# A selective-scan layer between two FFNs: scans dealt out by a table, convolution taps on TensorE, delta*u on GpSimd

## Chip, cores and metric

The kernel runs on one core of a Trainium2 chip. The metric is the device time of one execution in microseconds. Engines are named as in the profile: PE is TensorE (PEld its weight loads), DVE is VectorE, ACT is ScalarE, POOL is GpSimd, and SP issues DMA transfers.

## What is computed

The input x has 1024 tokens (2 sequences of 512) of 512 values. Three residual layers follow each other, each ahead with a layer norm of its own:

```
x = x + 0.5 * FFN(layernorm(x))
x = x + Mamba(layernorm(x))
x = x + 0.5 * FFN(layernorm(x))        # the same FFN weights again

FFN(x)   = (silu(x Wg^T) * (x Wu^T)) Wd^T          # Wg, Wu, Wd from int4 values and scales, 1792 wide
Mamba(x) : u, gate = split(x W_in^T)               # 1024 channels each
           u = silu(causal_conv(u, 4 taps per channel) + conv_b)
           dt, B, C = split(u Wx^T)                # 32, 16, 16; each RMS-normed, times a weight
           delta = softplus(dt Wdt^T + dt_bias)
           state = exp(delta * A) * state + (delta * u) * B     # per channel 16 states, over time
           y = (sum over states of state * C) + u * D
           return (y * silu(gate)) W_out^T
```

## The kernel before

Tokens go in four chunks of 256 (two per sequence); a state crosses from chunk 0 to 1 and from 2 to 3. Channels go in 8 tiles of 128, FFN columns in 14 tiles of 128. Each chunk has four kinds of stages: FFN of layer 1 (`(1, c)`), Mamba up to delta (`("m", c)`), the gate and output products (`("g", c)`), and FFN of layer 2 (`(2, c)`). The sixteen stages run in one fixed order, which `schedule` (L59) writes out; every engine walks through the same order with its own instructions.

The scans of a chunk are no stage of their own. They run beside the matmuls of later stages. A chunk has four passes of four states each. A pass walks through four pairs of channel tiles (`jj`), and in each pair through two halves `h` of two states. One such half needs:

- on POOL `weigh` (L366, the product of delta*u with B into `wbuf`, for two tiles by two states) and `add_up` (L376, two sums, L380 and L387, into y);
- on ACT `decay` (L513): four exponentials into PSUM (`dA`), two per channel tile;
- on DVE `scan` (L731): four scans along time into PSUM (`st`), and `times_c` (L751): two products with C into `zbuf`. For chunks 0 and 2 the last state is also copied to `carry`.

The buffers give the coupling. `wbuf` holds two halves, so a `weigh` waits for the scans two halves back; `dA` holds one half, so exponentials wait for the scan before; `zbuf` holds two halves. `schedule` names for each stage which passes run beside it: two passes (16 halves) in most FFN stages, one (8 halves) in each Mamba stage of chunks 1 and 2 and in each of the first three gate stages, none in the Mamba stage of chunk 3. FFN (1,1) runs only one pass, in its second part. `half` (L852) puts a half's scans around the two DVE steps of an FFN tile, `a_part` (L837) and `h_part` (L842).

In a Mamba stage PE makes a channel tile's u (L1164) into `acc`, ACT copies it to SBUF behind three columns of history (`conv_in`, L601) and makes the first tap (`tap_0`), DVE adds the three other taps (`tap`, L919), ACT takes the tanh (`conv_tanh`), DVE finishes `silu` (L931), and PE multiplies by Wx (L1171). Then come the squares (L967), the RMS norm with a power on POOL (L467), the transposes, the Wdt products (L1183) and eight softplus on ACT (L659). Delta*u is one DVE instruction for all eight tiles (`delta_u`, L985), inside the next FFN stage, and ACT's scaling of u by D (`y_init`, L661) comes ahead of it. The B and C rows go through a buffer in HBM and come back broadcast to all partitions; SP issues these loads (`load_bc`, L293). The layer norm's power is made on POOL for 128 tokens at a time (`norm_rstd`, L357). For most stages norm and normalisation are made in the stage before (`prepare`).

Weights of the FFNs are unpacked once in the first stage and then stay in SBUF. The Mamba and gate weights are streamed in slices of 256 KB through four buffers (`load_slices`, L277).

## Time and profile before

| what | us |
|---|---|
| median of 3 runs | 1033.77 (1033.36 to 1035.15) |
| the profiled execution's own time | 1035.52 |
| its span, first to last instruction | 1033.8 |
| busy PE | 798.0 |
| busy PE weight loads | 553.4 |
| busy DVE | 785.5 |
| busy ACT | 404.6 |
| busy POOL | 666.9 |

The mean granted clock of TensorE is 0.866 of its full 2.4 GHz. Busy times are of the whole span: the first 90 us unpack weights, and the last 100 us have no scans. Matmuls are pipelined, so their durations overlap; the starts tell the pace. In a timeline row the bracket at the end is the engine's idle time ahead of it and what ended it.

### The profile page before, as it was taken

Reading aid. Unit: us, or ns where it says so; the run is one execution under the profiler, and the core shown is the slowest. Engines: PE = TensorE matmul, PEld = TensorE weight load, DVE = VectorE, ACT = ScalarE, POOL = GpSimd, SP = SyncE. Lnnn points to the kernel's source line nnn. Section 1 sums busy time; section 2 is a strip of 40 time slices with the busy share of each in tenths; the row PEclk is TensorE's granted clock in tenths of the full one; section 3 lists DMA queues with packets and bytes.
Section 4 is the critical chain, followed back from the end, with each engine's and each line's share of the span. In section 5 each row is a group of like instructions: output and inputs, shape, how many; then the busy total and the mean of one; then the engine's idle time right before and its main releaser. Section 6 shows DMA issues by size and latency. Waiting matters only on the chain.

```text
span 1033.8 us, 12731 instructions
## 1 busy us (share of the span) xinstructions
PE 798.0 (77%) x4104; PEld 553.4 (54%) x4104; DVE 785.5 (76%) x1550; ACT 404.6 (39%) x979; POOL 666.9 (65%) x466
## 2 busy tenths in 40 slices
PE   3897799663498866627995969947989768989798
PEld 2665667352365543415663546626656535656565
DVE  6762717959999789898996999847899899982212
ACT  3222524344455433536543444325644334531100
POOL 2210106947599979558998989961779999990000
PEclk9998789976599978765998989968799898999899
DMA  9982210110101123101003321002110331004000
GB/s 307 330 265 87 87 66 2 41 61 21 42 1 42 51 74 121 62 21 42 9 34 102 113 72 42 1 0 83 42 42 1 123 105 38 2 1 142 1 1 21
DMA packets 40866, 69.63 MB, mean 67 GB/s; under 512 B 4032, under 2 KB 18624, under 8 KB 40800
## 3 DMA queue, kind: packets, MB, share of 16 engines
q1 hardware_dynamic: 40800, 68.82, 21.0%
q8 instruction: 32, 0.52, 0.2%
q14 instruction: 34, 0.28, 0.1%
HBM read 66.58 MB, written 2.23 MB: 67 GB/s over the span
## 4 chain that ended last, share of the span: by engine, by line
POOL 27%; PE 20%; DVE 13%; issue 12%; ACT 3%; DVEq 0%; POOLq 0%; ACTq 0%
POOL scanbuf L371 9%; POOL y L387 8%; POOL scanbuf L380 8%; PE gu L1093 6%; DVE st L748 6%; PE acc L1107 4%; PE gu L1195 3%; PE acc L1164 2%; PE gu L1066 2%; DVE u L935 2%; DVE scanbuf L763 1%; DVE hT_f L928 1%; PE acc L1201 1%; ACT dA L525 1%; PE acc L1183 1%
## 5 line engine op out<-in xcount | busy, mean ns | idle before, releaser
L371 POOL TENSOR_TENSOR scanbuf<-u,scanbuf 128x1024 f32<-128x1024 f32 x128 | 302.8, 2366 | 120.9 <-DVE st L748 76.4
L525 ACT ACTIVATE dA<-delta,a_sb 128x256 f32<-128x256 f32 x512 | 217.1, 468 | 114.1 <-DVE st L748 114.0
L1107 PE MATMUL acc<-wd,hT_f 128*128 128x512 f32 x448 | 221.2, 621 | 27.3 <-DVE hT_f L849 27.3
L748 DVE TENSOR_TENSOR_SCAN st<-dA,carry,scanbuf 128x256 f32<-128x256 f32 x256 | 176.8, 738 | 19.9 <-POOL scanbuf L371 7.7
L1093 PE MATMUL gu<-xT_f,wg 128*128 128x256 f16 x1344 | 177.9, 286 | 17.0 <-POOL wu L455 7.1
L1093 PEld LDWEIGHTS gu<-xT_f,wg 128*128 128x128 f16 x1344 | 136.5, 102 | 94.4 <-issue 70.2
L748 DVE TENSOR_TENSOR_SCAN st<-dA,scanbuf 128x256 f32<-128x256 f32 x256 | 161.4, 680 | 22.0 <-POOL y L387 7.1
L1093 PE MATMUL gu<-xT_f,wu 128*128 128x256 f16 x1344 | 175.0, 283 | 0.0
L387 POOL TENSOR_TENSOR y<-y,scanbuf 128x512 f32<-128x512 f32 x128 | 166.7, 1302 | 11.1
L763 DVE TENSOR_TENSOR scanbuf<-st,scanbuf 128x512 f32<-128x512 f32 x256 | 168.5, 676 | 1.1
L380 POOL TENSOR_TENSOR scanbuf<-scanbuf 128x512 f32<-128x512 f32 x128 | 163.6, 1278 | 1.0 <-DVE scanbuf L763 1.0
L550 ACT ACTIVATE tbuf<-gu 128x256 f32<-128x256 f32 x112 | 42.9, 383 | 276.5 <-PE gu L1093 266.6
L1093 PEld LDWEIGHTS gu<-xT_f,wu 128*128 128x128 f16 x1344 | 136.7, 102 | 20.6
L1107 PEld LDWEIGHTS acc<-wd,hT_f 128*128 128x128 f32 x448 | 79.8, 197 | 97.2 <-issue 70.4
L840 DVE SCALAR_TENSOR_TENSOR tbuf<-tbuf,gu 128x256 f32<-128x256 f32 x112 | 46.0, 410 | 78.6 <-ACT tbuf L550 78.6
L1066 PE MATMUL gu<-ident,xn 128*128 128x128 f32 x128 | 28.7, 399 | 84.4 <-ACT xn L489 72.8
L361 POOL TENSOR_TENSOR ln<-ln,neghalf 128x1 f32<-128x1 f32 x32 | 17.1, 552 | 117.7 <-DVE ln L716 117.7
L1195 PE MATMUL gu<-xT_f,stream 128*128 128x256 f32 x256 | 66.6, 417 | 29.6 <-DVE y L1007 28.9
L1164 PE MATMUL acc<-xT_f,stream 128*128 128x256 f32 x256 | 70.6, 442 | 19.3 <-ACT hist L612 16.0
L1195 PEld LDWEIGHTS gu<-xT_f,stream 128*128 128x128 f32 x256 | 53.1, 211 | 46.8 <-issue 36.8
L1164 PEld LDWEIGHTS acc<-xT_f,stream 128*128 128x128 f32 x256 | 57.0, 227 | 31.6 <-issue 16.9
L1066 PEld LDWEIGHTS gu<-ident,xn 128*128 128x128 f32 x128 | 23.0, 207 | 94.5 <-issue 79.5
(76 smaller groups left out, 672.9 us busy)
## 6 DMA issues: line engine op xcount, KB each, us to landing
stream<-in_wstream SPq DMA_DIRECT2D x96, 256.0 KB, 2.6
scanbuf<-bc_scratch SPq DMA_DIRECT2D x32, 512.0 KB, 4.6
scanbuf<-in_gate_q SPq DMA_DIRECT2D x6, 512.0 KB, 5.7
scanbuf<-in_gate_s SPq DMA_DIRECT2D x6, 512.0 KB, 6.9
scanbuf<-in_up_q SPq DMA_DIRECT2D x6, 512.0 KB, 7.1
scanbuf<-in_up_s SPq DMA_DIRECT2D x6, 512.0 KB, 8.7
y<-in_down_q SPq DMA_DIRECT2D x12, 256.0 KB, 4.1
y<-in_down_s SPq DMA_DIRECT2D x12, 256.0 KB, 5.2
```

The costliest lines, as they stand in the source:

```text
L371: nc.gpsimd.tensor_tensor(wbuf[:, 2 * h:2 * h + 2, :, :], u2[:, c % 2, bass.ds(2 * jj, 2), :].unsqueeze(2).to_broadcast([P, 2, QN, T]), bc ...
L380: nc.gpsimd.tensor_tensor(zbuf[:, h, 0, :, :], zbuf[:, h, 0, :, :], zbuf[:, h, 1, :, :], ALU.add).then_inc(zz_s[h], 1)
L387: nc.gpsimd.tensor_tensor(yj, yj, zbuf[:, h, 0, :, :], ALU.add).then_inc(sum_s, 1)
L525: ins = nc.scalar.activation(dA[k % 2][:, i, :], tile(delta2[:, c % 2, :, :], j), ACT.Exp, scale=a_sb[:, p, bass.ds(j, 1), a:a + 1].rearra ...
L748: ins = nc.vector.tensor_tensor_scan(st[k % 2][:, i, :], dA[k % 2][:, i, :], wbuf[:, k, i, :], init, ALU.mult, ALU.add)
L763: nc.vector.tensor_tensor(zbuf[:, k // 2, :, k % 2, :], st[k % 2][:, :, :], bcr[:, p % 2, 1, cs:cs + QN, :], ALU.mult).then_inc(z_s, 1)
L840: nc.vector.scalar_tensor_tensor(tbuf[:, s, :], tbuf[:, s, :], 1.0, gu[s][:, 0, :], ALU.add, ALU.mult).then_inc(a_s, 1)
L1066: ins = nc.tensor.transpose(tp[tt][:, k * P:(k + 1) * P], xn[:, tt, k * P:(k + 1) * P], ident[:])
L1093: ins = nc.tensor.matmul(gu[s][:, which, :], w[:, a, k, bass.ds(it * 256 + s * P, P)], xT16[:, b, k, :], start=(k == 0 and a == b), stop=( ...
L1107: ins = nc.tensor.matmul(acc[tt][:, :], hT[:, s, tt * P:(tt + 1) * P], tile(wd, it * 2 + s), start=starts, stop=ends)
L1164: ins = nc.tensor.matmul(wi[j % 2][0], w[:, k * P:(k + 1) * P], xT[:, k, :], start=(k == 0), stop=(k == KH - 1))
L1195: ins = nc.tensor.matmul(gu[j % 2][:, 0, :], w[:, k * P:(k + 1) * P], xT[:, k, :], start=(k == 0), stop=(k == KH - 1))
```

## The change

- `schedule`'s list of passes is replaced by a table `PLAN`. A "duo" is one half as above (two tiles by two states, 128 in all, 32 per chunk). For each stage the table gives how many duos come ahead of its loop, how many in each of its tiles, and for Mamba stages how many behind. Every engine takes the next duo in order, wherever the table says so.
- `times_c` makes one product for both tiles of a duo (`st` is one PSUM tensor of two banks now), with one copy to `carry`.
- For chunks 1 to 3 the convolution is made on PE: ACT makes 32 diagonal 128x128 matrices of the tap weights in the first stage (`make_taps`), SP stores them in HBM and streams them like weights, one slice of four taps per channel tile; PE multiplies them with the four shifted views of u into PSUM. ACT adds the bias and takes the tanh, DVE finishes `silu`. Chunk 0 keeps the taps on DVE.
- delta*u is four POOL products per chunk, each of two channel tiles, issued as soon as two softplus (and y's first values) are there. `y_init` moves into the Mamba stage. Factors of 0.5 move into the norm weights and into the constants.
- The squares of the RMS norm are made by ACT from PSUM, and for chunks 1 to 3 the norm reads PSUM too.
- The B/C loads are issued by ACT, behind the exponentials after which their buffer becomes free. The layer norm's power and product on POOL are one instruction for 256 tokens. The stages (1,3), (2,0), (2,1), (1,1), (1,2) and the gate stages are prepared in the stage before; Mamba stages and FFN (2,2) are not.

The table, the order of slices on PE and the scans' PSUM tensor:

```diff
+PLAN = {
+    (1, 1): (0, [0, 1, 1, 1, 1, 1, 1, 1, 1, 1, 1, 1, 1, 1]),
+    ("m", 1): (1, [2, 1, 1, 1, 1, 1, 1, 1], [1, 1]),
+    (1, 2): (1, [1, 1, 1, 1, 1, 1, 1, 1, 1, 1, 1, 1, 0, 0]),
+    ("g", 0): (1, [0, 1, 1, 1, 1, 1, 0, 0]),
+    ("m", 2): (1, [2, 1, 1, 1, 1, 1, 1, 1], [1, 1]),
+    (2, 0): (1, [1, 1, 1, 1, 1, 1, 1, 1, 1, 1, 1, 1, 1, 0]),
+    ("g", 1): (1, [0, 1, 1, 1, 1, 1, 0, 0]),
+    (1, 3): (2, [1, 1, 1, 1, 1, 1, 1, 1, 1, 1, 1, 1, 1, 1]),
+    ("m", 3): (1, [1, 0, 1, 0, 1, 0, 0, 0], [0, 0]),
+    (2, 1): (0, [0, 1, 1, 1, 1, 1, 1, 1, 1, 1, 1, 1, 1, 1]),
+    ("g", 2): (1, [0, 1, 1, 1, 1, 1, 0, 0]),
+    (2, 2): (1, [1, 1, 1, 1, 1, 1, 1, 1, 1, 1, 1, 1, 0, 0]),
+}
...
+TAPPED = [("in", 0)] + [w for j in range(1, DT) for w in (("in", j), ("taps", j - 1))] + [("taps", DT - 1)]
...
-        st = [ps(f"st{s}", [P, QN, T]) for s in range(2)]
+        st = ctx.enter_context(nc.psum_tensor("st", [P, 2, QN, T], F32))
```

POOL's part of a duo:

```diff
+            def duos(n):
+
+                for _ in range(n):
+                    weigh_up_to(summed[0] + 3)
+                    add_up()
```

POOL's delta*u:

```diff
+            def delta_u(c, jj):
+                g.wait_ge(mx_s, DT * c + 2 * jj + 2)
+                g.wait_ge(yi_s, DT * c + 2 * jj + 2)
+                u = u2[:, c % 2, 2 * jj:2 * jj + 2, :]
+                nc.gpsimd.tensor_tensor(u, u, delta2[:, c % 2, 2 * jj:2 * jj + 2, :], ALU.mult).then_inc(du_s, 1)
```

POOL in an FFN stage (the branch `head` is that of (1,1) and (2,1)):

```diff
+                if OPENS.get(stage) == "head":
+                    opened[0] += 1
+                    delta_u(TAIL[stage], 0)
+                    weigh_up_to(summed[0] + 2)
+                    for jj in range(1, TURNS):
+                        delta_u(TAIL[stage], jj)
+                duos(before)
+                for n in range(IT):
+                    duos(tiles[n])
+                    if n == 0 and nxt:
+                        norm_rstd(nxt)
+                    if OPENS.get(stage) == "tiles" and n < TURNS:
+                        delta_u(TAIL[stage], n)
```

ACT in the first stage:

```diff
+            def make_taps(j):
+                for k in range(K):
+                    ins = nc.scalar.activation(diag[j // TURNS][:, j % TURNS, k * P:(k + 1) * P], ident[:], ACT.Copy, scale=convw_sb[:, j, k:k + 1])
+                ins.then_inc(diag_s, 1)
```

ACT in the Mamba stages of chunks 1 to 3:

```diff
+                    for j in range(DT + 1):
+                        if j < DT:
+                            conv_in(j)
+                            duos(tiles[j])
+                        if j == NORM_AT + 2:
+                            normed(nxt)
+                        if j:
+                            conv_out(j - 1)
+                        if j >= 3:
+                            y_init(j - 3)
```

DVE in the Mamba stages of chunks 1 to 3:

```diff
+                if by_pe(c):
+                    for j in range(DT):
+                        duos(tiles[j])
+                        silu(j, gu[j % 2][:, 1, :])
+                        if j == NORM_AT:
+                            norm(nxt)
```

DVE's product with C:

```diff
-                nc.vector.tensor_tensor(zbuf[:, k // 2, :, k % 2, :], st[k % 2][:, :, :], bcr[:, p % 2, 1, cs:cs + QN, :], ALU.mult).then_inc(z_s, 1)
+                nc.vector.tensor_tensor(zbuf[:, h, :, :, :].rearrange("p n s t -> p s n t"), st[:, :, :, :],
+                                        bcr[:, p % 2, 1, QN * h:QN * h + QN, :].unsqueeze(1).to_broadcast([P, 2, QN, T]),
+                                        ALU.mult).then_inc(z_s, 1)
```

PE, the four taps of a channel tile:

```diff
+                            w = slice_in(("m", c), n)
+                            pe.wait_ge(ur_s, DT * c + j + 1)
+                            if j >= 2:
+                                pe.wait_ge(us_s, DT * c + j - 1)
+                            for k in range(K):
+                                ins = nc.tensor.matmul(gu[j % 2][:, 0, :], w[:, k * P:(k + 1) * P], ur[:, j % 2, k:k + T], start=(k == 0), stop=(k == K - 1))
```

## Rows read from the trace of the kernel before

**Rows 1.** Page, part 1: engine, busy us (share of span), instructions.
```profile
PE 798.0 (77%) x4104; PEld 553.4 (54%) x4104; DVE 785.5 (76%) x1550; ACT 404.6 (39%) x979; POOL 666.9 (65%) x466
```

**Rows 2.** Page, part 4: the chain, share of the span by engine.
```profile
POOL 27%; PE 20%; DVE 13%; issue 12%; ACT 3%; DVEq 0%; POOLq 0%; ACTq 0%
```

**Rows 3.** Groups by line and form: busy us, mean ns, idle before.
```profile
L380 POOL TENSOR_TENSOR scanbuf<-scanbuf 128x512 f32<-128x512 f32 x128 | 163.6, 1278 | 1.0 <-DVE scanbuf L763 1.0
...
L361 POOL TENSOR_TENSOR ln<-ln,neghalf 128x1 f32<-128x1 f32 x32 | 17.1, 552 | 117.7 <-DVE ln L716 117.7
...
L989 DVE SCALAR_TENSOR_TENSOR u<-delta,u 128x2048 f32<-128x2048 f32 x4 | 10.3, 2576 | 0.8 <-ACT y L665 0.8
```

**Rows 4.** Waits: engine, line, releaser, us in total, times, longest.
```profile
ACT dA L525 <- DVE st L748: 114.0, 82, 6.7
...
POOL scanbuf L371 <- DVE st L748: 76.4, 25, 11.0
...
POOL scanbuf L371 <- DVE u L989: 44.4, 2, 39.5
```

**Rows 5.** Timeline of POOL in FFN (1,2): start us, us, what.
```profile
304.27 2.36 POOL L371 TENSOR_TENSOR scanbuf<-u,scanbuf 128x1024 f32<-128x1024 f32 x1
...
309.17 2.35 POOL L371 TENSOR_TENSOR scanbuf<-u,scanbuf 128x1024 f32<-128x1024 f32 x1
```

**Rows 6.** Timeline of DVE in the same stage, two tiles.
```profile
303.70 0.41 DVE L840 SCALAR_TENSOR_TENSOR tbuf<-tbuf,gu 128x256 f32<-128x256 f32 x1
...
308.03 0.41 DVE L840 SCALAR_TENSOR_TENSOR tbuf<-tbuf,gu 128x256 f32<-128x256 f32 x1
```

**Rows 7.** Windows: us, busy us by engine, granted clock, DMA share, GB/s.
```profile
162.00:926.00 764.00, 571.88 (x2883) 394.00 (x2880) 672.69 (x1340) 339.35 (x843) 637.25 (x431) 0.85 0.15 47
...
96.00:120.00 24.00, 20.77 (x96) 18.21 (x96) 14.68 (x36) 11.87 (x41) 0.00 (x0) 0.86 0.29 89
...
424.00:440.00 16.00, 6.57 (x24) 5.43 (x25) 15.96 (x22) 6.01 (x18) 10.31 (x7) 0.68 0.09 24
```

**Rows 8.** Timeline of chunk 2's Mamba stage.
```profile
433.12 0.87 ACT L525 ACTIVATE dA<-delta,a_sb 128x256 f32<-128x256 f32 x2 [2.59 <-DVE st L748]
...
433.73 2.67 DVE L748 TENSOR_TENSOR_SCAN st<-dA,carry,scanbuf 128x256 f32<-128x256 f32 x4
...
434.75 5.58 PE L1164 MATMUL acc<-xT_f,stream 128*128 128x256 f32 x16 [7.52 <-ACT hist L612]
...
436.31 1.27 DVE L763 TENSOR_TENSOR scanbuf<-st,scanbuf 128x512 f32<-128x512 f32 x2
...
437.50 3.38 DVE L935 SCALAR_TENSOR_TENSOR u<-u,hT_f 128x256 f32<-128x256 f32 x2
```

**Rows 9.** Timeline: softplus of chunk 0, and the first weigh.
```profile
127.69 0.84 ACT L659 ACTIVATE delta<-acc,dtb_sb 128x256 f32<-128x256 f32 x2 [0.86 <-PE acc L1183]
...
162.62 4.67 POOL L371 TENSOR_TENSOR scanbuf<-u,scanbuf 128x1024 f32<-128x1024 f32 x2 [39.49 <-DVE u L989]
```

**Rows 10.** Groups by line: ACT, copy of u and tanh of the convolution.
```profile
L611 ACT ACTIVATE ur<-acc 128x256 f32<-128x256 f32 x16 | 6.2, 385 | 0.5
...
L626 ACT ACTIVATE u<-tbuf 128x256 f32<-128x256 f32 x16 | 5.8, 417 | 0.0
```

**Rows 11.** Chain in order of time, last gate stage: start, us, what.
```profile
930.71 6.96 PE gu L1195 x32
```

**Rows 12.** Timeline of PE: chunk 3's Mamba, FFN (2,1), last gate stage.
```profile
690.50 1.94 PE L1066 MATMUL gu<-ident,xn 128*128 128x128 f32 x8 [9.26 <-ACT xn L489]
...
729.83 1.46 PE L1093 MATMUL gu<-xT_f,wg 128*128 128x256 f16 x6
...
926.21 1.56 PE L1066 MATMUL gu<-ident,xn 128*128 128x128 f32 x8 [2.89 <-DVE hT_f L849]
```

**Rows 13.** Page, part 6: DMA issues, KB each, median us to landing.
```profile
scanbuf<-bc_scratch SPq DMA_DIRECT2D x32, 512.0 KB, 4.6
```

**Rows 14.** Timeline of POOL: its last sum.
```profile
930.86 1.28 POOL L387 TENSOR_TENSOR y<-y,scanbuf 128x512 f32<-128x512 f32 x1
```

More of the change, by code:

```diff
@@ new lines, with place @@
+OPENS = {stage: "head" if STARTS[stage] == PER_CHUNK * c else "tiles" for stage, c in TAIL.items()}
+for stage in STAGES:
+    if stage[0] == "g":
+        assert STARTS[stage] >= PER_CHUNK * (stage[1] + 1)
+    if OPENS.get(stage) == "tiles":
+        assert STARTS[stage] + PLAN[stage][0] + sum(PLAN[stage][1][:TURNS]) <= PER_CHUNK * TAIL[stage]
+    if OPENS.get(stage) == "head":
+        assert PLAN[stage][0] == 0 and PLAN[stage][1][0] == 0
+def place(d):
+    c, q = divmod(d, PER_CHUNK)
+    p, q = divmod(q, PER_PASS)
+    return c, p, q // 2, q % 2
@@ L124, in carried @@
 def carried(c):
-    return 4 * CHUNK_TURNS * sum(1 for b in range(c) if (b + 1) % PER_BATCH)
+    return PER_CHUNK * sum(1 for b in range(c) if (b + 1) % PER_BATCH)
 def first(*values):
@@ L444, in ffn @@
+            def ffn(layer, c, nxt):
+                stage = layer, c
+                before, tiles = PLAN[stage]
+                if stage not in PREPARED:
+                    norm_rstd(stage)
+                if stage == STAGES[0]:
                     up_low(0, 0)
@@ L467, in mamba, with out @@
                 nc.gpsimd.tensor_tensor(rms[:], ms[:], neghalf[:, :].rearrange("p (a b) -> p a b", a=3), ALU.pow).then_inc(rms_s, 1)
-                finish(pas)
-            def out(c, pas, nxt):
+                for n in behind:
+                    duos(n)
+            def out(c, nxt):
+                before, tiles = PLAN["g", c]
                 if ("g", c) not in PREPARED:
                     norm_rstd(("g", c))
-                rest(("g", c))
-                run_pass(pas, True)
-                prepare(nxt)
+                duos(before)
+                for n in range(DT):
+                    duos(tiles[n])
+                    if n == 0 and nxt:
+                        norm_rstd(nxt)
             schedule(ffn, mamba, out)
@@ L534, in gate_up_high, with duos @@
+            def duos(n):
+                for _ in range(n):
+                    decay()
             def gate_up_high(i, n, b):
@@ L800, in multiply, with parts, duos @@
+            begun = [0]
+            def parts(n):
+                for _ in range(n):
+                    d, part = divmod(begun[0], 3)
+                    begun[0] += 1
+                    if part == 2:
+                        times_c(d)
+                    else:
+                        scan(d, part)
+            def duos(n):
+                parts(3 * n)
             def multiply(half, b):
@@ L969, in mamba @@
+                    for s in range(2):
+                        silu(DT - 2 + s, conv_a[1][:, s, :])
+                    norm(nxt)
+                dve.wait_ge(sq_s, TT + c)
                 nc.vector.tensor_reduce(gsum, ssq.rearrange("p a (g e) -> p a g e", e=N), AX_X, ALU.add).then_inc(gsum_s, 1)
```

811 lines of the change are left out of this document (358 added, 453 removed).

## The prediction

> **What bounds the kernel now.** I read the busy table of the page first. GpSimd (POOL) is busy 666.9 us and VectorE (DVE) 785.5 us of a span of 1033.8 us [rows 1], and neither share says which one sets the time. The chain of waits does: its largest share by engine is POOL, 27% [rows 2]. A "duo" below is what one call of weigh serves: two channel tiles by two states, thus one `weigh` (L371) and two sums (L380, L387) on POOL, four scans and the two products with C on DVE, four exponentials on ScalarE (ACT). There are 128 duos. The timeline inside an FFN stage shows POOL's beat: two weighs start 304.27 and 309.17, so 4.90 us a duo with POOL never idle [rows 5]. On DVE, one FFN tile with its duo starts 4.33 us after the one before [rows 6]. So in an FFN stage POOL has the longer beat by 0.57 us, and 128 duos cannot take less than 128 x 4.90 = 627 us of POOL from the first weigh on.
>
> POOL does not run at that beat all the time. The first weigh starts at 162.62 [rows 9] and the transposes of the last gate stage, which end the part with scans, start at 926.21 [rows 12]: 764 us, in which POOL is busy 637 [rows 7]. So 127 us of POOL are idle there. The waits name them: 76.4 us for scans on DVE (L748) and 44.4 us for delta*u (L989) [rows 4], 39.5 of the latter ahead of the first weigh [rows 9]. The scans are late in the Mamba stages. The timeline of the third of them (chunk 2) shows why: DVE, never idle, goes through taps and `silu` (two silus take 3.38 us, and next to them lie scans and products), while PE waits 7.52 us for the next tile [rows 8]. What follows 926.21 is 107.6 us of the last gate stage and the last FFN, without scans.
>
> **The change part by part.** I add up POOL's work and idle from the first weigh to the last sum, and then the tail, against the profiled execution: span 1033.8, time 1035.52. The median of the runs shown, 1033.77, lies 1.75 below the latter and equals the span, so a predicted span is taken as the predicted median.
>
> Start. Today the first weigh waits for all of delta*u at 162.62. In the new code delta*u of a pair goes on POOL as soon as two softplus are done; the first pair of softplus starts at 127.69 now [rows 9]. Four scalings of y come ahead of the next stage's normalisation on ACT: 4 x 0.42 = 1.7 by the nearest ACT row [rows 10], with the squares some 2.4 in all. But the loads of the first B and C rows now leave from ACT's queue behind the eighth softplus, near 136, and land 4.6 us after issue [rows 13]; so the first weigh is at 142, 20.6 earlier. (Ends: 134, were the load early, and 148.)
>
> Work on POOL. 128 duos x 4.90 = 627. delta*u: 16 instructions of 512 columns like L380's 1.28 [rows 3] = 20.5; DVE loses 4 x 2.58 for it [rows 3]. The layer-norm powers become one of two columns instead of two of one: 11 stages at some 0.9, an estimate from L361's 0.55 for one column [rows 3], and three powers of the RMS norm at over 1: 14. Sum 661.
>
> The rows price this move at twice: 1.28 us for 512 columns on POOL against 2.58 / 4 = 0.64 on DVE [rows 3], and it goes onto the engine with the longer beat, though the wait of 39.5 ahead of the first weigh speaks for it [rows 9]. The Trainium skill, GPSIMD Engine Reference, section 4.1 (Engine selection), puts an elementwise product of two tiles on VectorE, since GpSimd is about twice as slow there. By that rule alone the move is a loss of the 20.5 and the time without it would be near 972; by the rows of the wait it returns as much at the start.
>
> DVE. Taps go from DVE in chunks 1 to 3 (72 of 96 instructions), squares too; the two products of a duo become one of twice the width. Two take 1.27 together [rows 8]; one of 1024 columns should lie between 1.1 and 1.3. Nothing of this counts by itself, as POOL has the longer beat; it counts because it takes the DVE queue in the Mamba stages off the path. If it were slower by 0.6 us a duo, DVE would pass POOL's beat.
>
> Mamba stages with scans (chunks 1 and 2). One channel tile now needs: on PE the projection, 6.96 / 4 = 1.74 us at full clock [rows 11], the four tap products, of the same shape and count, 1.74, and the Wx products, an eighth of the columns, 0.2 to 0.5: 4.0. On ACT the copy 0.39 [rows 10] with two copies of three columns, 0.7 together by estimate, four exponentials 2 x 0.87 [rows 8], bias and tanh 0.39 + 0.42 and the scaling of y, also 0.42 [rows 10]: 3.7. On DVE four scans 2.67 [rows 8], the product 1.2, and silu 0.41, as its second operand lies in PSUM now like that of L840 [rows 6]: 4.3. On POOL 4.90. The closed loop is: scans 2.67, then exponentials of the second half 0.87, bias and tanh 0.85, silu 0.41: 4.8, with semaphores 5.0. So the tile takes 5.0 and POOL is almost full. Both stages carry 12 duos (8 before), and POOL loses only the ends. A handover between stages passes the update of x, its statistics, the power, the normalisation and the transposes in turn, by my estimate 8 us and up, of which a duo that POOL still has covers 4.9: I take 6 and 11 us for these two stages, one with a duo more ahead of it.
>
> FFN and gate stages. They carry 13, 13, 14, 16, 13, 13 duos (before 8, 16, 16, 16, 16, 16) and 6 each (8 before), at POOL's beat. The last tiles of an FFN that have no duo take at least 4.3 each all the same [rows 6], and POOL runs dry beside them: two tiles, 8 idle before gate stage 0; one, 5 before stage 1; none, 3 before stage 2; and by the handover 5 at the head of FFN (1,3) and 6 at that of (2,2), whose norm is not prepared.
>
> The last Mamba stage (chunk 3). It had no scans and took from the transposes at 690.50 to the FFN's first product at 729.83, 39.3 [rows 12]. Now it has 4 duos, and the tap products lie on its path: 39.3 + 8 x 1.74 = 53, then some 10 until the eighth softplus is done and chunk 3's rows have landed (4.6 [rows 13]). That is 63 until the next weigh with 25 of POOL's work (4 duos and the small ones), so 38 idle. This is the one place where the change costs time, some 14.
>
> Idle together 6 + 8 + 11 + 5 + 5 + 38 + 3 + 6 = 82. POOL ends at 142 + 661 + 82 = 885. Today the last sum ends at 932.1 [rows 14], 6 us behind the transposes at 926.21; the last duo now belongs to tile 11 of 14, and the two tiles behind it make up for that. The transposes are at 885, and the tail of 107.6 is untouched: 992.6.
>
> Other edits I cost at nothing: 32 diagonal products on ACT (0.3 each, estimate from half of L611's width [rows 10]) and 2 MB stored lie beside the weight staging, in which ACT waits; without cover they are 9 us. The 48 slices instead of 24 in chunks 1 to 3 come through SP, two per 5 us. The 32 B/C loads on ACT's queue cost it issue slots; ACT has 1.1 us spare a tile.
>
> **The rivals.**
> (a) PE at its lower clock. In the Mamba stage of chunk 2 the granted clock is 0.68, PE 6.57 us busy of 16 [rows 7]: 64% of the time at 1.2 GHz and the rest at 2.4. If the taps run there too, a tile costs PE 2 x 4.0 = 8.0: 16 tiles x 3.0 + 8 x 4.0 = 80 us, 1072. It decides in the loop over channel tiles, and the gain of 41 is gone once half of the 24 tiles run so. Against it: chunk 0's stage, PE 20.77 busy of 24, has 0.86 [rows 7], and with taps PE has 4.0 us of work in a tile of 5.0. The Trainium skill, TensorE: Matmul & The Clock Gate, part 1, has the slow clock as the default that activity releases; by that, the taps would bring their own clock along, and (a) would not come; no row here has this loop.
> (b) The loop of a tile doesn't overlap: scans, product, exponentials, bias, tanh, silu one after another are 2.67 + 1.2 + 0.87 + 0.85 + 0.41 = 6.0. 16 tiles and 8 tiles of gate stages at 1.0 more: 1016. For it: ACT waited for scans 82 times, 114.0 us in all [rows 4]; against: the FFN loop has the same crossing and keeps its beat [rows 6].
> (c) Tighter: POOL idles at chunk 3's stage alone (45 us): 142 + 661 + 45 + 107.6 = 955. For: the counts per stage match POOL's beat; against: each stage ends in a handover as above.
> (d) It does not do what it says: the Mamba stages stay as long as now, because ACT and DVE, in order, block each other across the stage's end; the 20 us of start and the 20 of delta*u cancel: 1030 to 1036.
>
> **How the numbers follow.** Forecast (975 to 1010) 0.47, (c) 0.17, (b) with 1010 to 1030 0.20, (a) 0.12, (d) 0.04. The likeliest is 992. The range 950 to 1032 leaves out (a) and a little below. What counts as no change is within 0.2%, 2 us. Faster 0.47 + 0.17 + 0.20 = 0.84; (d) is split, so same 0.03 and slower 0.13.
>
> **What would show it.** Right: POOL busy some 670 to 680, its idle between first weigh and last sum near 80; first weigh near 142; tap products at 1.74 a tile; a granted clock over 0.8 in the loops of chunks 1 and 2; chunk 3's Mamba stage 10 to 15 us longer. Wrong: DVE or ACT named as releaser of L371's successor by more than 100 us, PE's taps over 3 us a tile, a duo's beat over 5.1 us in FFN stages, or the weight staging ending later than now.

## The result, and the profile after

The changed kernel takes 1016.69 us (median of 4 runs, 1014.49 to 1020.3), the kernel before 1034.31 beside it (4 runs, 1033.36 to 1035.15): a ratio of 0.983, interval 0.980 to 0.986. It became 17.6 us faster. I had forecast a gain of 42 us; less than half of it came. The profiled execution took 1014.49 with a span of 1012.7, so it is the quickest of the four, whose others took 1 to 6 us more, and its rows account for a gain of 21.1 us in span.

The page of the kernel after, parts 1 and 2 (engine, busy us, share; then POOL's busy tenths in 40 slices), to be read beside [rows 1]:

```profile
PE 834.4 (82%) x4296; PEld 579.1 (57%) x4296; DVE 705.4 (70%) x1298; ACT 417.7 (41%) x1010; POOL 674.7 (67%) x450
...
POOL 3210049979979986796999959974399986970000
```

DVE lost 80 us of work, PE gained 36 and POOL 8. The digits of POOL show what the sum of the prediction was about: nines, with a dip wherever a stage hands over to the next.

The groups by line of the kernel after, POOL (as [rows 3]), and its wait for scans (as [rows 4]):

```profile
L401 POOL TENSOR_TENSOR scanbuf<-u,scanbuf 128x1024 f32<-128x1024 f32 x128 | 301.5, 2356 | 75.2 <-DVE st L813 57.7 <-DMA scanbuf<-bc_scratch 17.3
...
L438 POOL TENSOR_TENSOR u<-u,delta 128x512 f32<-128x512 f32 x16 | 20.1, 1272 | 12.1 <-ACT delta L734 12.1
```
```profile
POOL scanbuf L401 <- DVE st L813: 57.7, 18, 10.3
```

POOL's wait for scans fell from 76.4 to 57.7 us only [rows 4], though the taps have left DVE. The wait for delta*u of 44.4 has gone; 17.3 for the B/C loads and 12.1 for the softplus took its place.

The timeline of the kernel after: POOL's first weigh, a beat of POOL in FFN (2,2), its last sum, and the transposes of the last gate stage on PE (as [rows 5, 9, 12, 14]; start us, us, what):

```profile
141.05 4.67 POOL L401 TENSOR_TENSOR scanbuf<-u,scanbuf 128x1024 f32<-128x1024 f32 x2 [9.33 <-DMA scanbuf<-bc_scratch]
...
865.39 2.36 POOL L401 TENSOR_TENSOR scanbuf<-u,scanbuf 128x1024 f32<-128x1024 f32 x1
...
870.28 2.35 POOL L401 TENSOR_TENSOR scanbuf<-u,scanbuf 128x1024 f32<-128x1024 f32 x1
...
903.92 1.26 POOL L419 TENSOR_TENSOR y<-y,scanbuf 128x512 f32<-128x512 f32 x1
...
907.59 1.04 PE L1058 MATMUL gu<-ident,xn 128*128 128x128 f32 x8
```

The first weigh starts at 141.05 (forecast 142), a duo takes 4.89 us (4.90), the last sum ends at 905.18 (885). Between first weigh and last sum lie 764.1 us. POOL's gaps over 0.1 us there add up to 105 us, so its work is 659 (661). What is off is the idle time: 105 for 82, and with it the last sum came 20 us late.

From the starts of the transposes on PE, which open every stage, the stages compare as follows (before, after, difference in us): FFN (1,1) 87.1, 91.1, +4.0; Mamba of chunk 1 64.0, 53.7, -10.3; FFN (1,2) 80.5, 88.1, +7.6; gate 0 52.5, 44.0, -8.5; Mamba of chunk 2 64.7, 53.7, -11.0; FFN (2,0) 80.8, 88.9, +8.1; gate 1 51.6, 43.9, -7.7; FFN (1,3) 86.7, 85.5, -1.1; Mamba of chunk 3 29.3, 38.3, +9.0; FFN (2,1) 83.8, 81.3, -2.5; gate 2 47.0, 46.1, -0.9; FFN (2,2) 75.6, 68.9, -6.7; the rest 107.6, 105.1, -2.5; chunk 0's Mamba +1.4. So the two Mamba stages with scans and the three gates gave 38 us; three FFN stages and chunk 3's Mamba stage took back 29, and the other places gave 11.

**Where the 20 us lie.** POOL's gaps by place, measured (forecast): Mamba of chunk 1 and the head of the FFN behind it 14.7 (6); end of that FFN 3.4 (8); from gate 0 to the head of FFN (2,0) 21.8 (11); before gate 1 1.2 (5); head of FFN (1,3) 10.3 (5); chunk 3's Mamba stage 37.9 (38); before gate 2 0 (3); from gate 2 to the tiles of FFN (2,2) 12.7 (6). (These are the 25 gaps over 0.6 us, 102 in all.) All of the excess is at heads of stages: the four handovers there took 59.5 us, not 28, while the three ends of FFN stages took 4.6, not 16. The timeline of the kernel after at the head of chunk 1's Mamba stage shows why:

```profile
217.73 3.78 PE L1154 MATMUL acc<-xT_f,stream 128*128 128x256 f32 x8 [0.69 <-ACT xT_f L529]
...
221.63 0.20 ACT L642 ACTIVATE ur<-hist 128x3 f32<-128x3 f32 x1 [3.95 <-PE acc L1154]
...
222.20 1.67 ACT L558 ACTIVATE dA<-delta,a_sb 128x256 f32<-128x256 f32 x4
...
223.21 2.44 DVE L813 TENSOR_TENSOR_SCAN st<-dA,scanbuf 128x256 f32<-128x256 f32 x4 [10.28 <-ACT dA L558]
...
225.79 2.36 POOL L401 TENSOR_TENSOR scanbuf<-u,scanbuf 128x1024 f32<-128x1024 f32 x1 [6.88 <-DVE st L813]
```

Read it from below. POOL waits 6.88 us for scans, DVE waits 10.28 for exponentials, and these start at 222.20 only. Their inputs had long been there; but in ACT's queue they stand behind the copy of the first projected tile (L642), for which ACT itself waits 3.95 us for PE. The wait table names DVE as POOL's releaser; the cause is two engines further, in ScalarE's order. ACT's wait is as long as PE's first projection, 3.78 us. That projection runs at the lower clock, 1.2 GHz: over the window 215.10 to 225.60 the granted clock is 0.50. Inside the loop, at 231.93, a projection of the same tile size takes 1.99 us.

### The profile page after: what moved, and what is told of

It reads as the page before. It is cut to its first block and busy times, and to the rows that moved or that the text cites. A ratio compares the mean times of both kernels' runs of the same rounds, so it can differ in the third digit from the quotient of the medians.

```text
span 1012.7 us, 12711 instructions
## 1 busy us (share of the span) xinstructions
PE 834.4 (82%) x4296; PEld 579.1 (57%) x4296; DVE 705.4 (70%) x1298; ACT 417.7 (41%) x1010; POOL 674.7 (67%) x450
## 5 line engine op out<-in xcount | busy, mean ns | idle before, releaser
L401 POOL TENSOR_TENSOR scanbuf<-u,scanbuf 128x1024 f32<-128x1024 f32 x128 | 301.5, 2356 | 75.2 <-DVE st L813 57.7
L558 ACT ACTIVATE dA<-delta,a_sb 128x256 f32<-128x256 f32 x512 | 221.3, 468 | 227.0 <-DVE st L813 226.8
L813 DVE TENSOR_TENSOR_SCAN st<-dA,carry,scanbuf 128x256 f32<-128x256 f32 x256 | 176.6, 741 | 28.0 <-ACT dA L558 14.8
L1085 PE MATMUL gu<-xT_f,wg 128*128 128x256 f16 x1344 | 177.1, 285 | 21.8 <-DVE xT_f L790 8.1
L813 DVE TENSOR_TENSOR_SCAN st<-dA,scanbuf 128x256 f32<-128x256 f32 x256 | 160.7, 680 | 49.1 <-ACT dA L558 30.2
L1085 PE MATMUL gu<-xT_f,wu 128*128 128x256 f16 x1344 | 171.5, 279 | 0.0
L419 POOL TENSOR_TENSOR y<-y,scanbuf 128x512 f32<-128x512 f32 x128 | 162.4, 1269 | 10.9
L412 POOL TENSOR_TENSOR scanbuf<-scanbuf 128x512 f32<-128x512 f32 x128 | 162.3, 1268 | 11.1 <-DVE scanbuf L825 11.1
L825 DVE TENSOR_TENSOR scanbuf<-st,scanbuf 128x1024 f32<-128x1024 f32 x128 | 155.4, 1214 | 1.4
L384 POOL TENSOR_TENSOR ln<-ln,neghalf 128x2 f32<-128x2 f32 x16 | 11.3, 704 | 108.5 <-DVE ln L782 108.5
L1154 PE MATMUL acc<-xT_f,stream 128*128 128x256 f32 x256 | 69.9, 425 | 13.5 <-ACT hist L645 10.7
L1058 PE MATMUL gu<-ident,xn 128*128 128x128 f32 x128 | 26.6, 377 | 52.5 <-ACT xn L509 49.6
L1154 PEld LDWEIGHTS acc<-xT_f,stream 128*128 128x128 f32 x256 | 52.1, 212 | 26.7 <-ACT hist L645 14.9
L1222 PE MATMUL acc<-stream,y 128*128 128x512 f32 x128 | 58.6, 606 | 0.0
```

The lines of the kernel that those rows point to most:

```text
L401: nc.gpsimd.tensor_tensor(wbuf[:, 2 * h:2 * h + 2, :, :], u2[:, c % 2, 2 * jj:2 * jj + 2, :].unsqueeze(2).to_broadcast([P, 2, QN, T]), bcr ...
L412: nc.gpsimd.tensor_tensor(zbuf[:, h, 0, :, :], zbuf[:, h, 0, :, :], zbuf[:, h, 1, :, :], ALU.add).then_inc(zz_s, 1)
L419: nc.gpsimd.tensor_tensor(yj, yj, zbuf[:, h, 0, :, :], ALU.add).then_inc(sum_s, 1)
L558: ins = nc.scalar.activation(dA[s][:, i, :], delta2[:, c % 2, 2 * jj + s, :], ACT.Exp, scale=a_sb[:, p, 2 * jj + s, QN * h + i:QN * h + i ...
L813: ins = nc.vector.tensor_tensor_scan(st[:, s, i, :], dA[s][:, i, :], wbuf[:, 2 * h + s, i, :], init, ALU.mult, ALU.add)
L825: nc.vector.tensor_tensor(zbuf[:, h, :, :, :].rearrange("p n s t -> p s n t"), st[:, :, :, :], bcr[:, p % 2, 1, QN * h:QN * h + QN, :].uns ...
```

## Experiments

Theory A: the missing 20 us are POOL idle at handovers, because ACT's exponentials stand in order behind an instruction that waits for the handover. Theory B: the handover's own chain sets the time, and POOL's idle time is only where it shows. The runs came in three sets, each with its own runs of the kernel before (1035.7, 1034.6 and 1035.4 us). Ratios are to these; "idle" is POOL's gaps over 0.1 us between first weigh and last sum.

| run | us | ratio, interval | idle us |
|---|---|---|---|
| changed kernel again | 1016.5 | 0.983, 0.981 to 0.984 | 105 |
| exponentials before projection | 1007.9 | 0.974, 0.971 to 0.976 | 95 |
| exponentials before softplus | 1008.5 | 0.974, 0.973 to 0.975 | 98 |
| a duo behind each gate | 1015.5 | 0.981, 0.979 to 0.983 | 103 |
| delta*u on VectorE | 1008.9 | 0.975, 0.973 to 0.977 | 114 |
| first B/C loads by SyncE | 1005.9 | 0.972, 0.970 to 0.974 | 100 |
| the three moves of ScalarE's order | 994.1 | 0.960, 0.959 to 0.962 | 82 |
| all of these | 988.7 | 0.956, 0.954 to 0.958 | 94 |
| one tap of four | 1012.8 | 0.978, 0.977 to 0.979 | 102 |
| chunk 3's Mamba stage fuller | 1013.7 | 0.979, 0.977 to 0.980 | 103 |
| combined, delta*u half on VectorE | 987.1 | 0.953, 0.952 to 0.955 | 87 |
| combined, delta*u on POOL | 987.7 | 0.954, 0.952 to 0.955 | 76 |

**The baseline.**

> The changed kernel once more, as the baseline of the runs beside it. Both theories: 1014 to 1020 us, a ratio to the kernel before of 0.980 to 0.986, and the idle time of POOL between its first weigh and its last sum near 102 us, as in the profile of it (141 to 905 us, 662 us of work).

It came out so: first weigh 142.5, last sum 907.1, idle 105.

**Exponentials ahead of the first projection.**

```diff
-    ("m", 1): (1, [2, 1, 1, 1, 1, 1, 1, 1], [1, 1]),
+    ("m", 1): (2, [1, 1, 1, 1, 1, 1, 1, 1], [1, 1]),
...
-                duos(max(before - 1, 0))
                 transposed(("m", c))
+                duos(max(before - 1, 0))
```

(The same count is changed for chunk 2; the lines below stand in ACT's `mamba`.)

> In the Mamba stages of chunks 1 and 2 the exponentials of the second duo move on ScalarE from behind the copy of the first projection tile to ahead of it; the order on every other engine stays. Theory A (the 20 us that I did not foresee are POOL idle at handovers, because exponentials stand in ScalarE's in-order queue behind an instruction that waits for the handover): ScalarE is idle for 3.6 to 4.0 us there, so the two stalls of POOL, 6.88 and 5.06 us, shrink by 4 to 5 us each; 1007 to 1010 us. Theory B (the chain of the handover itself, update of x, norm, transposes, projection, sets the time, and POOL's idle time is only where it shows): POOL's idle moves to a later place of the same stage, 1015 to 1019 us. Theory C (the POOL instruction that waits for the norm is what costs): no change in 6.36 us at the norm, the other stall goes, 1011 to 1014 us.

It measured 1007.9, 8.6 us below the changed kernel. The same place in its timeline:

```profile
217.87 1.66 ACT L558 ACTIVATE dA<-delta,a_sb 128x256 f32<-128x256 f32 x4
...
218.02 3.78 PE L1154 MATMUL acc<-xT_f,stream 128*128 128x256 f32 x8 [0.69 <-ACT xT_f L529]
218.86 2.44 DVE L813 TENSOR_TENSOR_SCAN st<-dA,scanbuf 128x256 f32<-128x256 f32 x4 [5.60 <-ACT dA L558]
...
221.45 2.36 POOL L401 TENSOR_TENSOR scanbuf<-u,scanbuf 128x1024 f32<-128x1024 f32 x1 [2.22 <-DVE st L813]
```

The exponentials run while PE projects, the projection starts no later behind the transposes than it did, and POOL waits 2.22 us, not 6.88. Against the baseline the stage of chunk 1 shrank by 4.6 us (53.7 to 49.1), that of chunk 2 by 2.4 (54.0 to 51.6). So 7.0 of the 8.6 us lie where the order was changed; the others lie in places that were not (gate 0 took 1.7 more, gate 1 2.9 less). In place that is theory A, and for chunk 1 in size too. In chunk 2 the stall fell from 5.4 to 0.7, but 2.0 us of new idle time came later in the same stage, a part of what B had said. The norm's instruction on POOL was not the cost, as C had it: POOL waits 7.76 us there in this run, and the time fell all the same.

**Exponentials ahead of the softplus.**

```diff
-    ("m", 1): (1, [2, 1, 1, 1, 1, 1, 1, 1], [1, 1]),
-    (1, 2): (1, [1, 1, 1, 1, 1, 1, 1, 1, 1, 1, 1, 1, 0, 0]),
+    ("m", 1): (1, [2, 1, 1, 1, 1, 1, 1, 1], [1, 2]),
+    (1, 2): (0, [1, 1, 1, 1, 1, 1, 1, 1, 1, 1, 1, 1, 0, 0]),
```

(And so for chunk 2 and FFN (2,0). VectorE's and POOL's orders do not change by this.)

> At the end of the Mamba stages of chunks 1 and 2 the exponentials of one more duo stand on ScalarE ahead of the eight softplus, not behind them. Theory A: the stalls of 4.68 and 4.99 us at the head of the FFN stages that follow go, and the softplus come some 2 us later, which the first FFN tiles wait for; net 4 to 8 us less, 1009 to 1013 us. Theory B: the FFN stages begin 2 us later each and POOL idles behind them instead; 1016 to 1021 us.

It measured 1008.5. The table load that follows the last softplus, and POOL's weigh at the FFN's head, first in the kernel after and then in this run:

```profile
285.31 1.28 ACT L558 ACT_TABLE_LOAD   x1
...
290.13 2.35 POOL L401 TENSOR_TENSOR scanbuf<-u,scanbuf 128x1024 f32<-128x1024 f32 x1 [4.68 <-DVE st L813]
```
```profile
286.04 2.36 POOL L401 TENSOR_TENSOR scanbuf<-u,scanbuf 128x1024 f32<-128x1024 f32 x1
286.35 1.28 ACT L558 ACT_TABLE_LOAD   x1
```

The stall of 4.68 us is gone, and the softplus end 1.0 us later, 0.4 if counted from the transposes that open the FFN stage (268.79, and 269.42 in this run), less than the 2 I had reckoned: while the exponentials run, PE finishes the products for the softplus, which then need not wait for them one by one. The two FFN stages took 84.0 for 88.1 and 84.7 for 88.9.

**A duo behind each gate.**

```diff
                 for n in range(DT):
                     duos(tiles[n])
                     if n == 1 and nxt:
                         normed(nxt)
+                duos(behind[0])
```

(On ACT; on POOL and VectorE likewise, there ahead of `add_acc`. The stage after has one duo fewer ahead of its tiles.)

> In the gate stages of chunks 0, 1 and 2 one duo that stood ahead of the next stage comes between the last product of the gate and the addition to x, on ScalarE, VectorE and POOL: VectorE waits there 5.6 us for TensorE's output projection. Theory A: of the stalls of 6.36, 10.25 and 5.84 us behind the gates each loses about 4 us; 1004 to 1009 us, less where VectorE's addition to x then comes late. Theory B: the addition to x, the norm and the transposes behind it come as late as the duo is long on VectorE (4 us) less the 5.6 us of waiting, so nothing is lost, but POOL idles as much in the stage that follows; 1015 to 1020 us. Theory C: only the gate of chunk 0 has the norm right behind it, so only its 6.36 us shrink; 1011 to 1014 us.

It measured 1015.5, a miss for A and inside B's band. Behind gate 0 the kernel after and this run (POOL's waits in order; in this run also VectorE's addition to x and ACT's next exponentials):

```profile
398.91 0.71 POOL L384 TENSOR_TENSOR ln<-ln,neghalf 128x2 f32<-128x2 f32 x1 [6.36 <-DVE ln L782]
...
401.51 2.36 POOL L401 TENSOR_TENSOR scanbuf<-u,scanbuf 128x1024 f32<-128x1024 f32 x1 [1.62 <-DVE st L813]
...
411.49 2.35 POOL L401 TENSOR_TENSOR scanbuf<-u,scanbuf 128x1024 f32<-128x1024 f32 x1 [5.06 <-DVE st L813]
```
```profile
394.11 2.35 POOL L401 TENSOR_TENSOR scanbuf<-u,scanbuf 128x1024 f32<-128x1024 f32 x1 [1.38 <-DVE st L815]
...
397.33 1.29 DVE L876 SCALAR_TENSOR_TENSOR x<-acc,x 128x512 f32<-128x512 f32 x2 [2.04 <-PE acc L1225]
...
400.48 0.71 POOL L384 TENSOR_TENSOR ln<-ln,neghalf 128x2 f32<-128x2 f32 x1 [1.45 <-DVE ln L784]
...
409.61 1.67 ACT L559 ACTIVATE dA<-delta,a_sb 128x256 f32<-128x256 f32 x4
...
413.38 2.36 POOL L401 TENSOR_TENSOR scanbuf<-u,scanbuf 128x1024 f32<-128x1024 f32 x1 [11.92 <-DVE st L815]
```

The duo fits ahead of the addition: VectorE still waits 2.04 us for PE there. But the next duo, taken from the head, has its exponentials behind the projection at 409.61, so POOL idles 11.92 us instead: 1.38 + 1.45 + 11.92 = 14.8, where it had been 6.36 + 1.62 + 5.06 = 13.0. What I moved was the duo that covered the handover, and the idle time moved with it, as B had said. By A, both the order of ACT and the number of duos ahead of a handover have to be right; the next run separates the two.

**The three moves together**, with the duos ahead of each next stage left in place.

```diff
-    ("m", 2): (1, [2, 1, 1, 1, 1, 1, 1, 1], [1, 1]),
-    (1, 3): (2, [1, 1, 1, 1, 1, 1, 1, 1, 1, 1, 1, 1, 1, 1]),
-    (2, 2): (1, [1, 1, 1, 1, 1, 1, 1, 1, 1, 1, 1, 1, 0, 0]),
+    ("m", 2): (2, [0, 1, 1, 1, 1, 1, 1, 1], [1, 2]),
+    (1, 3): (2, [1, 1, 1, 1, 1, 1, 1, 1, 1, 1, 1, 1, 1, 0]),
+    (2, 2): (1, [1, 1, 1, 1, 1, 1, 1, 1, 1, 1, 1, 0, 0, 0]),
```

> The exponentials moved ahead of the first projection and ahead of the softplus (as in the two runs that gained 8 us each), and one duo behind each gate, this time with as many duos left ahead of the next stage's norm or first tile as before, so that ScalarE has one ready to go on with. Theory A: 8.6 + 8 for the first two moves, and of the 29 us of POOL's idle time behind the three gates some 4 us at each: 988 to 994 us. Theory B' (behind a gate the chain of x update, norm and transposes sets the time, a duo there only moves the idle time): 999 to 1002 us. If the two moves gain the same microseconds: 1006 us and up.

It measured 994.1, 22.4 us below the changed kernel, with POOL's idle time down by 24 to 82; B' had 999 and up. At the head of FFN (1,3), behind gate 1, POOL's idle time fell from 10.5 in the baseline to 2.9. The 82 us are the number that my sum had assumed, and the time is 2 us from my forecast. ACT's order and the placing of duos alone close the gap, without a change to any work. That the total fits so well is luck in part: the handovers still take 33.7 us for my 28, the ends of FFN stages 4.5 for my 16.

**delta*u back on VectorE.**

```diff
-                nc.gpsimd.tensor_tensor(u, u, delta2[:, c % 2, 2 * jj:2 * jj + 2, :], ALU.mult).then_inc(du_s, 1)
+                nc.vector.tensor_tensor(u, u, delta2[:, c % 2, 2 * jj:2 * jj + 2, :], ALU.mult).then_inc(du_s, 1)
```

(The function is called at the same points, but in VectorE's program.)

> delta*u alone goes back to VectorE, sixteen products of 128x512 at the places where GpSimd had them; the rest of the change stays. GpSimd loses 16 x 1.27 = 20.3 us of work. Theory A (GpSimd's work and its idle time add up to the time): the eight products of chunks 1 and 2 stand between duos with no idle time, so their 10 us come back whole; of the eight at the heads of chunks 0 and 3 two wait for the softplus anyway and six stand ahead of the third weighing, which waits for scans, so 2 to 6 us more: 1001 to 1005 us. Theory B (the chain of the handover sets the time): 1013 to 1018 us. VectorE gets some 0.7 us a product (by its additions of 128x512 to x, 0.65 us each), which delay its scans by up to 11 us where it is late: this would bring 1010 to 1015 us. By the Trainium skill (GPSIMD Engine Reference, Engine selection) all 20 us come back, 996 us.

It measured 1008.9: 7.6 us, not 12 to 16 and not 20. By stages all of it lies at the two heads, FFN (1,1) 88.1 for 91.5 in the baseline and FFN (2,1) 78.2 for 81.4. In FFN (1,2) and FFN (2,0), where POOL lost 5 us of work each, the time rose by 0.6 and 0.9. PE's gate products of tiles 0, 6 and 13 in FFN (1,2), first in the baseline and then in this run, show that two changes cancel:

```profile
285.80 2.74 PE L1085 MATMUL gu<-xT_f,wg 128*128 128x256 f16 x12
...
317.48 1.47 PE L1085 MATMUL gu<-xT_f,wg 128*128 128x256 f16 x12
...
354.09 1.47 PE L1085 MATMUL gu<-xT_f,wg 128*128 128x256 f16 x12
```
```profile
282.59 2.74 PE L1086 MATMUL gu<-xT_f,wg 128*128 128x256 f16 x12
...
319.87 1.47 PE L1086 MATMUL gu<-xT_f,wg 128*128 128x256 f16 x12
...
351.86 1.47 PE L1086 MATMUL gu<-xT_f,wg 128*128 128x256 f16 x12
```

The first six tiles, four of which hold a product on VectorE, take 37.3 us for 31.7. From tile 6 to tile 13 it is 32.0 for 36.6, as POOL is no longer behind there. (In FFN (2,0) it is 38.5 for 32.7, then 31.4 for 35.8.) The timeline of this run shows what the product costs on VectorE, once while POOL is idle and then beside it:

```profile
132.06 0.69 DVE L869 TENSOR_TENSOR u<-u,delta 128x512 f32<-128x512 f32 x1 [2.46 <-ACT delta L721]
...
293.30 2.35 POOL L401 TENSOR_TENSOR scanbuf<-u,scanbuf 128x1024 f32<-128x1024 f32 x1
...
294.07 2.12 DVE L869 TENSOR_TENSOR u<-u,delta 128x512 f32<-128x512 f32 x1
295.61 1.71 POOL L412 TENSOR_TENSOR scanbuf<-scanbuf 128x512 f32<-128x512 f32 x1
...
302.09 1.56 DVE L869 TENSOR_TENSOR u<-u,delta 128x512 f32<-128x512 f32 x1
```

The same product takes 0.69 us in the eight cases in which POOL is idle and 1.55 to 2.12 in the eight beside it. Beside it, it ends about half a microsecond after POOL's running instruction does (296.19 against 295.65), and POOL's next sum takes 1.71 instead of 1.27 us. Its mean over all sixteen is 1.21 us, hardly less than POOL's 1.27. The Trainium skill, "SBUF — State Buffer", section "SBUF: two separate sides", has VectorE and GpSimd share one pair of ports under an exclusive lock, which a VectorE instruction with two SBUF inputs takes; whichever comes second stands still. The rows agree with it: 2.12 and 1.56 for 0.69, and 1.71 for 1.27.

**The first B/C loads by SyncE.**

```diff
                 sp.dma_start(bc_dram[c], ssmT[R:SSM, :]).then_inc(bcst_s, 16)
+                if c in (0, 3):
+                    sp.wait_ge(bcst_s, 16 * (c + 1))
+                    ...
+                            sp.dma_start(bcr[:, m % 2, w, :, :],
+                                         bc_dram[c, w * N + p * 2 * QN:w * N + (p + 1) * 2 * QN, :].partition_broadcast(P)).then_inc(bc_s[m % 2], 16)
```

> At the heads of chunks 0 and 3 the first two loads of B and C are issued by SyncE as soon as their store has landed, not by ScalarE behind the eighth softplus. Theory A as I put it ahead (the first weigh sets the end): first weigh 5 us earlier in each of the two, 1005 to 1008 us. Theory A with ScalarE's order in it: the weighings come 5 us earlier, but the first exponentials stand behind the tanh of the first FFN tile as before, so the first sum moves only by what VectorE did between, 2 to 3 us a head: 1009 to 1013 us. Theory B: 1015 to 1019 us.

It measured 1005.9, in the band of the simple form: the loads leave at 129.51 (135.78 in the baseline), and the first weigh starts where this row of its timeline has it,

```profile
135.96 4.66 POOL L410 TENSOR_TENSOR scanbuf<-u,scanbuf 128x1024 f32<-128x1024 f32 x2 [3.63 <-DMA scanbuf<-bc_scratch]
```

6.5 us ahead of the baseline's 142.49. Chunk 1's Mamba stage came 6.5 us earlier than in the baseline, and FFN (2,1), the other head, took 77.2 for 81.4: together 10.7, and the time fell by 10.6. So the step "the first weigh sets the end" of my sum holds one to one.

**One tap of four.**

```diff
-                            for k in range(K):
-                                ins = nc.tensor.matmul(gu[j % 2][:, 0, :], ..., start=(k == 0), stop=(k == K - 1))
+                            for k in (K - 1,):
+                                ins = nc.tensor.matmul(gu[j % 2][:, 0, :], ..., start=True, stop=True)
```

> Leaves out three of the four taps of the convolution in chunks 1 to 3: TensorE multiplies by one diagonal only, 0.45 us a tile instead of 1.9. Theory A (in chunks 1 and 2 the tile loop runs at POOL's beat of 4.9 us, and only in chunk 3, at 3.8 us a tile, is TensorE's work what sets the pace): nothing in chunks 1 and 2, in chunk 3 up to 8 x 1.35 = 11 us; 1006 to 1012 us. Rival (the taps delay the handovers, so they cost in every chunk): 10 us a chunk, 985 to 995 us. Rival (the chain in.copy.tap.bias.tanh sets chunk 3's pace, not TensorE): 1014 to 1018 us.

This kernel leaves out three of the four taps, so it does not compute the layer; only its time counts here. It measured 1012.8, a little above A's band. Windows over the Mamba stages of chunks 1 and 3 (us, then busy us of PE, PEld, DVE, ACT, POOL, granted clock, DMA share, GB/s), first of the kernel after, then of this run:

```profile
215.10:268.79 53.69, 39.46 (x168) 32.81 (x169) 38.00 (x70) 31.66 (x87) 45.59 (x31) 0.82 0.32 98
672.98:711.29 38.31, 35.68 (x169) 30.58 (x169) 15.96 (x34) 21.80 (x63) 14.58 (x12) 0.91 0.37 111
```
```profile
216.10:269.70 53.60, 34.33 (x120) 27.18 (x121) 38.01 (x70) 31.63 (x87) 45.52 (x31) 0.69 0.32 98
673.50:708.70 35.20, 29.57 (x120) 23.81 (x121) 15.96 (x34) 21.19 (x63) 14.52 (x12) 0.79 0.41 120
```

With a quarter of the tap products the stage with scans is as long as before; chunk 3's is 3.1 us shorter, not 11. In the time the taps cost next to nothing on PE; without them the granted clock is lower, 0.69 for 0.82 and 0.79 for 0.91. What the taps would cost at an equal clock the run does not tell.

**Chunk 3's Mamba stage fuller.**

```diff
-    (1, 3): (2, [1, 1, 1, 1, 1, 1, 1, 1, 1, 1, 1, 1, 1, 1]),
-    ("m", 3): (1, [1, 0, 1, 0, 1, 0, 0, 0], [0, 0]),
+    (1, 3): (2, [1, 1, 1, 1, 1, 1, 1, 1, 1, 1, 0, 0, 0, 0]),
+    ("m", 3): (1, [1, 1, 1, 1, 1, 1, 1, 0], [0, 0]),
```

> Four duos move from the FFN stage ahead of chunk 3's Mamba stage into that stage (one a tile in seven of its tiles, not in three); all else as changed. Theory A: the FFN stage loses 4 x 4.9 = 19.6 us of POOL's beat but ends on TensorE's own pace, some 68 us (as the last FFN with twelve duos in its tiles) instead of 85.5, so 17 less; the Mamba stage's tiles go from 3.8 to 4.9 us where a duo is added, 4 to 5 us more; net 1002 to 1006 us. Theory B (POOL's 38 us idle in that stage are the price of the stage's own chain, with DVE or ScalarE unable to take a duo a tile without delaying the tile): the Mamba stage grows by as much as the FFN stage shrinks; 1014 to 1018 us.

It measured 1013.7, just under B's band. The Mamba stage grew by 5.3 us, about as reckoned, but the FFN stage shrank by 8.9, not 17. The end of that FFN stage, first in the baseline and then in this run (PE's last gate product, POOL's power for the next norm, the next transposes):

```profile
655.67 1.47 PE L1085 MATMUL gu<-xT_f,wg 128*128 128x256 f16 x12
...
672.72 0.71 POOL L384 TENSOR_TENSOR ln<-ln,neghalf 128x2 f32<-128x2 f32 x1
...
674.76 1.94 PE L1058 MATMUL gu<-ident,xn 128*128 128x128 f32 x8 [8.27 <-ACT xn L509]
```
```profile
654.74 1.47 PE L1085 MATMUL gu<-xT_f,wg 128*128 128x256 f16 x12
...
663.67 0.71 POOL L384 TENSOR_TENSOR ln<-ln,neghalf 128x2 f32<-128x2 f32 x1 [10.59 <-DVE ln L782]
...
665.71 1.94 PE L1058 MATMUL gu<-ident,xn 128*128 128x128 f32 x8 [4.75 <-ACT xn L509]
```

From the last gate product to the next transposes pass 11.0 us, not 19.1. In the baseline POOL comes to the power last, straight from its duos. Without four of them it is there early and waits 10.59 us for the statistics, which come at the end of the stage's own chain: PE's last products and the addition to x. So of the 4 x 4.9 = 19.6 us of POOL's work 8.9 are gained and 10.6 come back as idle time. The pace of the tiles is hardly touched: 4.49 us with a duo, 4.34 for the last ones without. My 68 us came from FFN (2,2), which took 68.9, but the stage behind it is prepared ahead; this one still takes 76.7.

**All together.** The combined kernels have the three moves of order, the loads by SyncE, and in the last two the fuller stage; they differ in where delta*u is.

> All of it together: ScalarE's order, a duo behind each gate, delta*u on VectorE, the first B/C loads of chunks 0 and 3 by SyncE. Theory A: the gains add, since each takes idle time or work from the same engine at another place: 972 to 985 us. Theory B: not below 995 us.

> ScalarE's order, a duo behind each gate, first B/C loads by SyncE, chunk 3's Mamba stage filled, and delta*u on VectorE only at the heads of chunks 0 and 3, where POOL waits and holds no duo; in chunks 1 and 2 it stays on POOL. Theory A with VectorE's products of two operands in SBUF standing still while POOL works (0.69 us each at the heads, 1.6 to 2.1 between duos): 974 to 980 us, at least 1 us below the run that has all delta*u on VectorE less the 12 us of the fuller stage. If it is only POOL's work that counts, the two chunks lose 10 us again: 984 to 990 us.

> The same with all of delta*u on POOL. Theory A: 3 POOL products of 1.27 us go ahead of the third weigh at each of two heads, so 3 to 7 us above the run beside it: 979 to 986 us. If the gain of the products on VectorE at the heads is hidden by the later exponentials: the same as the run beside it.

They measured 988.7 (all delta*u on VectorE), 987.1 (at the two heads only) and 987.7 (none). All three beat both kernels, and the last two are equal within their intervals, so once the loads come early it does not matter where delta*u is made at the heads. Theory A's bands missed in all three. The second time lies in the band for POOL's work alone, but not for its reason: a loss of 10 us in chunks 1 and 2 did not come. The gains of delta*u on VectorE (all at the two heads) and of the early loads (at the same heads) are the same microseconds: FFN (1,1) and FFN (2,1) take 88.1 and 78.2 us with the first, 85.5 and 77.2 with the second, 85.5 and 77.5 with both. And the 12 us that I had put in for the fuller stage were about 1: FFN (1,3) and chunk 3's Mamba stage take 119.9 us together in the second kernel, 121.2 in the first.

## Why the prediction was off

- **First weigh at 142**: 141.05, and the run with the early loads shows that the end follows it. Right, with its reason: the loads behind the eighth softplus on ACT's queue (first issue 134.66, 9.33 us of POOL waiting).
- **POOL's work 661**: 659. Beat 4.89, delta*u 16 x 1.27, the wide product on DVE 1.21 us (1.1 to 1.3).
- **Idle 82**: 105 in the trace; of it the four handovers, 59.5 for 28. This is the step that failed, as I had put it: "A handover between stages passes the update of x, its statistics, the power, the normalisation and the transposes in turn, by my estimate 8 us and up, of which a duo that POOL still has covers 4.9". The chain itself is of that size: at the head of chunk 1's Mamba stage 11.1 us pass from the last addition to x (206.66) to the first projection (217.73), and for 3.8 of them the power stands in POOL's own queue behind a duo (statistics done at 209.25, power from 213.07). What I did not see is that the duo behind it cannot start when POOL is free: its exponentials stand on ACT behind the instruction that waits for the handover, and at the FFN heads behind eight softplus and a table load. I had counted ACT's time a tile (3.7 us, not full) and not its order. Moving the exponentials gave 8.6 and 8.0 us; if gains add, the placing of duos behind the gates gave the rest of 22.4. That the error of the places together was 20 us and not 31 is luck: the ends of FFN stages, where I had 16, took 4.6.
- **Chunk 3's Mamba stage**: 38 idle, as measured, but by luck, out of wrong parts. I had 63 us to the next weigh; it was 55.5, and POOL's work in it was 17.6, not 25. The run without three of the four taps is 3.1 us shorter there, at a lower clock; I had charged 14 for all four, as if nothing lay beside them.
- **Tail**: from the transposes to the end 105.1 (107.6). The transposes start 2.4 us behind the last sum.
- **The model behind the sum.** Work plus idle time of POOL is an account that always closes; I used it as if every microsecond of POOL's work were worth one. It is at a stage's start (early loads). Inside FFN stages it is not. The 5 us taken off POOL in FFN (1,2) gained nothing: the tiles with a product on VectorE lost 5.6 us, the tiles behind them gained 4.6. Four duos taken out of FFN (1,3) gained 8.9 of 19.6 us, and the rest became idle time, since another chain then ended last.
- **Rival (a), PE at its lower clock**: refuted. Over the loops of chunks 1 and 2 the granted clock is 0.90 and 0.96, and once they run it is 1.00, that is 2.4 GHz (windows of the kernel after, columns as above):

```profile
217.73:256.88 39.15, 35.10 (x150) 29.19 (x151) 30.76 (x58) 24.42 (x72) 31.80 (x20) 0.90 0.42 128
403.57:443.92 40.35, 33.44 (x150) 27.97 (x151) 31.98 (x51) 24.41 (x72) 34.74 (x23) 0.96 0.41 124
240.00:260.00 20.00, 15.31 (x78) 13.14 (x76) 18.01 (x37) 13.35 (x39) 19.69 (x13) 1.00 0.39 116
```

  and a tile's four taps take 1.7 to 1.9 us. The rule I cited beside it (the Trainium skill, "TensorE: Matmul & The Clock Gate", part 1) agrees with these rows: the taps brought their clock along, and without three of them it fell.
- **Rival (b)** names the time that came (1010 to 1030), but not its reason: the tile loop does overlap, with POOL busy 19.69 of 20 us in the last of these windows.
- **The rule on GpSimd's products** (the Trainium skill, GPSIMD Engine Reference, Engine selection), by which the time without the move would be 20 us lower, is not borne out here: 7.6 us alone, and nothing in the combined kernel, since the product on VectorE took 1.55 to 2.12 us beside a working POOL, not 0.64. Where POOL is idle the factor is there, 0.69 us for 1.27.

## What to carry to other kernels

Where one engine's idle time is what a plan is to reduce, follow each gap back through the releasers until an engine is found that was idle with its inputs ready: it waits in its own queue's order, and a line moved there costs nothing. Before crediting an engine's saved work in full, read in the same stage what would end next without it: here the statistics of the next norm, which came when half of the saved 19.6 us was gained. A plan that spreads work over stages needs, at every handover, one unit whose inputs are all made before the handover's first wait.
